# The start of a decoder layer: order of projections, scratch stores, rows of maxima and input loads

## What was changed

Batch 0 is projected in the order of chunks 0, 2, 1, 3, and the store of each pair of chunks has a semaphore of its own, so that the stacks of the first two groups of heads can be loaded after the first pair. VectorE makes the second and third step of the split of batch 0, which GpSimd made before. Batch 1 is normalised after that; its last two projections stand between the first heads' maxima. In SyncE's program the stack loads of batch 0 are spread between other transfers, the rows of maxima of group 0 stand ahead of all x loads of batches 2 to 7, and the loads of batches 3 to 7 move into batch 0 of the loop. The small loads at the start are put in another order, with a semaphore for the three that the first projection needs.

```diff
...
 PARTS_Q = (0, 0, 0, 1, 1, 2)
 PARTS_K = (0, 1, 2, 0, 1, 0)
 NS = len(PARTS_Q)
+CHUNKS = (0, 2, 1, 3)
 KS_ROWS = NS * HD
 KM_ROWS = KS_ROWS + 2
 SC = 64
...
 
 
         x_in = [sem(f"x_in{i}") for i in range(B)]
-        w_in = sem("w_in")
+        w_in = sem("w_in"); w_first = sem("w_first")
         init = sem("init"); ones_in = sem("ones_in")
         bn_done = sem("bn_done"); mv_done = sem("mv_done")
         rstd_done = sem("rstd_done"); norm_done = sem("norm_done"); xb_done = sem("xb_done")
         tr_done = sem("tr_done"); xnT_done = sem("xnT_done")
         qkmm_done = sem("qkmm_done"); qk_done = sem("qk_done"); q1_done = sem("q1_done")
         r1_done = sem("r1_done"); q2_done = sem("q2_done"); q3_done = sem("q3_done")
-        scr_out = sem("scr_out"); stack_in = [sem(f"stack_in{g}") for g in range(NG)]
+        scr_out = [sem(f"scr_out{i}") for i in range(2)]
+        stack_in = [sem(f"stack_in{g}") for g in range(NG)]
         vmm_done = sem("vmm_done"); v_done = sem("v_done")
         mx_ready = sem("mx_ready"); max_done = sem("max_done")
         tm_done = sem("tm_done"); m1_done = sem("m1_done"); m2_done = sem("m2_done")
...
 
         @block.sync
         def _(sp):
-            for b in range(2):
+            def batch_load(b):
                 sp.dma_start(xs[:, b * TB:(b + 1) * TB, :], x[b].rearrange("(t p) d -> p t d", p=P)
                              ).then_inc(x_in[b], 16)
+
+            batch_load(0)
+            for dst, src in ((ident[:], ident_d), (wqk[:], wqk_t), (bqks[:], bqk)):
+                sp.dma_start(dst, src).then_inc(w_first, 16)
+            batch_load(1)
             for dst, src in (
-                (ident[:], ident_d),
-                (wqk[:], wqk_t), (bqks[:], bqk),
                 (wv[:], wv_t),
-                (wp[:], wp_t),
                 (bvs[:], bv.partition_broadcast(P)), (bps[:], bp.partition_broadcast(P)),
-                (const[:], const_d), (wr[:], wr_t), (tri_f[:], tri_d),
+                (tri_f[:], tri_d), (const[:], const_d),
+                (wp[:], wp_t), (wr[:], wr_t),
             ):
                 sp.dma_start(dst, src).then_inc(w_in, 16)
 
-            def scratch_out(a, par, c):
-
-                sp.wait_ge(q3_done, 4 * a + c + 1)
+            def scratch_out(a, par, i):
+
+                sp.wait_ge(q3_done, 4 * a + i + 1)
                 apart(sp)
-                if c == 0 and not (isinstance(a, int) and a < 2):
+                if i == 0 and not (isinstance(a, int) and a < 2):
                     for g in range(NG):
                         sp.wait_ge(stack_in[g], 16 * 2 * NS * (a - 1))
                 apart(sp)
+                c = CHUNKS[i]
                 sp.dma_start(scratch[par, :, c].rearrange("n p s -> p n s"), parts[:, :, c, :]
-                             ).then_inc(scr_out, 16)
+                             ).then_inc(scr_out[i // 2], 16)
 
             def stack_load(a, par, g):
 
+                if g % 2 == 0:
+                    sp.wait_ge(scr_out[g // 2], 32 * (a + 1))
+                    apart(sp)
                 if g == 0:
-                    sp.wait_ge(scr_out, 64 * (a + 1))
-                    apart(sp)
                     if not (isinstance(a, int) and a < 2):
                         sp.wait_ge(s_ready, 64 * (a - 1))
                     apart(sp)
...
                     turned_store(b - 2)
                 if nxt:
                     stack_load(b + 1, 1 - par, 1)
+                if isinstance(b, int) and b == 0:
+                    for a in range(3, B):
+                        batch_load(a)
                 if prv:
                     context_load(b - 1)
                 max_rows(b, par, 2)
...
                     scratch_out(b + 2, par, 3)
 
 
+            for i in range(3):
+                scratch_out(0, 0, i)
+            stack_load(0, 0, 0)
+            scratch_out(0, 0, 3)
+            stack_load(0, 0, 1)
             sp.wait_ge(tri_set, 1)
             for i in range(2):
                 sp.dma_start(KS[i][KS_ROWS:KM_ROWS], tri[:, 1, :]).then_inc(ones_in, 16)
-            for c in range(4):
-                scratch_out(0, 0, c)
-            for g in range(NG):
-                stack_load(0, 0, g)
-            for c in range(4):
-                scratch_out(1, 1, c)
-            for b in range(2, B):
-                sp.dma_start(xs[:, b * TB:(b + 1) * TB, :], x[b].rearrange("(t p) d -> p t d", p=P)
-                             ).then_inc(x_in[b], 16)
+            stack_load(0, 0, 2)
+            for i in range(4):
+                scratch_out(1, 1, i)
             max_rows(0, 0, 0)
+            stack_load(0, 0, 3)
+            batch_load(2)
             batch(0, 0)
             batch(1, 1)
             with sp.Fori(0, 2) as i:
...
                 mm.then_inc(tr_done, 1)
                 return xnT_done, KD * a + k + 1
 
-            def project_qk(a, c, prev):
+            def project_qk(a, i, prev):
                 pe.wait_ge(xnT_done, KD * (a + 1))
                 misc_free(prev)
+                c = CHUNKS[i]
                 for k in range(KD):
-                    mm = pe.matmul(projected(a, c)[:], wqk[:, k, c * P:(c + 1) * P],
+                    mm = pe.matmul(projected(a, i)[:], wqk[:, k, c * P:(c + 1) * P],
                                    xnT[0][:, k, :],
                                    start=(k == 0), stop=(k == KD - 1))
                 mm.then_inc(qkmm_done, 1)
-                return qk_done, 4 * a + c + 1
+                return qk_done, 4 * a + i + 1
 
             def project_v(a, i, prev):
                 misc_free(prev)
...
                         in_end = context_values(b - 1, 1, in_end)
                 return in_mid, in_end
 
-            pe.wait_ge(w_in, 16 * 10)
+            pe.wait_ge(w_first, 16 * 3)
             used = [None, None]
-            for a in range(2):
-                for k in range(KD):
-                    used[k % 2] = transposes(a, k, used[k % 2])
-                for c in range(4):
-                    used[c % 2] = project_qk(a, c, used[c % 2])
-                if a == 0:
-                    for i in range(2):
-                        used[i % 2] = project_v(0, i, used[i % 2])
-            in_mid, in_end = used
+            for k in range(KD):
+                used[k % 2] = transposes(0, k, used[k % 2])
+            for i in range(4):
+                used[i % 2] = project_qk(0, i, used[i % 2])
+            pe.wait_ge(w_in, 16 * 7)
+            for i in range(2):
+                used[i % 2] = project_v(0, i, used[i % 2])
+            for k in range(KD):
+                used[k % 2] = transposes(1, k, used[k % 2])
+            for i in range(2):
+                used[i % 2] = project_qk(1, i, used[i % 2])
             for m in range(AHEAD):
                 for _ in max_scores(0, 0, m):
                     pass
+                if m < 2:
+                    used[m % 2] = project_qk(1, 2 + m, used[m % 2])
+                    in_mid, in_end = used
                 if m == 4:
                     in_end = turn_max(0, 0, in_end)
             last = in_mid, in_end
...
                     act.wait_ge(vmm_done, 2 * a)
                 act.activation(xnT[0][:, k, :], projected(a, k)[:], ACT.Copy).then_inc(xnT_done, 1)
 
-            def copy_qk(a, c):
-                act.wait_ge(qkmm_done, 4 * a + c + 1)
-                if not (isinstance(a, int) and a == 0 and c < 2):
-                    act.wait_ge(r1_done, 4 * a + c - 1)
-                act.activation(qk[:, c % 2, :], projected(a, c)[:], ACT.Identity,
+            def copy_qk(a, i):
+                act.wait_ge(qkmm_done, 4 * a + i + 1)
+                if not (isinstance(a, int) and a == 0 and i < 2):
+                    act.wait_ge(r1_done, 4 * a + i - 1)
+                c = CHUNKS[i]
+                act.activation(qk[:, i % 2, :], projected(a, i)[:], ACT.Identity,
                                bias=bqks[:, c:c + 1]).then_inc(qk_done, 1)
 
-            def second_part(a, c):
-                act.wait_ge(r1_done, 4 * a + c + 1)
+            def second_part(a, i):
+                act.wait_ge(r1_done, 4 * a + i + 1)
                 if not (isinstance(a, int) and a == 0):
-                    act.wait_ge(scr_out, 64 * a)
-                act.activation(parts[:, 1, c, :], rest[:, c % 2, :], ACT.Copy).then_inc(q2_done, 1)
+                    act.wait_ge(scr_out[i // 2], 32 * a)
+                act.activation(parts[:, 1, CHUNKS[i], :], rest[:, i % 2, :], ACT.Copy
+                               ).then_inc(q2_done, 1)
 
             def copy_o(b, g):
                 act.wait_ge(pv_done, SLOTS * b + TB * (g + 1))
...
                     if prv and s == 14:
                         copy_probs(b - 1)
 
-            for b in range(2):
-                act.wait_ge(x_in[b], 16)
+            act.wait_ge(x_in[0], 16)
             norm(0)
-            act.wait_ge(w_in, 16 * 10)
+            act.wait_ge(w_first, 16 * 3)
             for a in range(2):
                 for k in range(KD):
```

(111 more changed lines are left out.)

## The program it belongs to

```python
x = x + attn(layernorm(x))          # 16 heads of 16, softmax, output projection
x = x + xattn(layernorm(x), ctx)    # one head, 64 context rows
x = x + ffn(layernorm(x))           # router with 8 experts, top 2, and a shared expert

def attn(x, qkv_w, qkv_b, proj_w, proj_b):
    qkv = einsum('bsd,ed->bse', x, qkv_w) + qkv_b
    q, k, v = split into 16 heads of 16
    p = softmax(q @ k.T / sqrt(16))
    return einsum('bse,de->bsd', p @ v, proj_w) + proj_b
```

## Where the time went without the edit

| Quantity | Value |
|---|---|
| Time, median of 3 runs | 998.96 us (997.87 to 999.01) |
| Time of the profiled execution | 996.2 us |
| Span of the profiled execution | 994.4 us |
| TensorE, busy share of the span | 87% |
| VectorE | 68% |
| ScalarE | 60% |
| GpSimd | 26% |
| Granted TensorE clock, 30 to 40 us | 1.00 |
| 40 to 50 us | 0.54 |
| 50 to 80 us | 0.50 |
| 80 to 100 us | 0.95 |
| DMA, mean busy share, 0 to 10, 30 to 40 us | 0.81, 0.55 |
| 40 to 50, 50 to 60, 60 to 70, 70 to 80 us | 0.97, 1.16, 1.08, 0.56 |

### One profiled run, no edit

The page is one execution under the profiler, slowest core; times in us unless marked ns, Lnnn a source line. Parts: engine busy times, 40 slices in busy tenths (PEclk is TensorE's granted clock), DMA queues, the critical chain, the costliest instruction groups (busy, mean ns, idle before and its releaser), DMA issues.

```text
span 994.4 us, 20451 instructions
## 1 busy us (share of the span) xinstructions
PE 866.7 (87%) x5232; PEld 514.6 (52%) x5233; DVE 680.4 (68%) x1656; ACT 600.7 (60%) x1355; POOL 262.4 (26%) x253
## 2 busy tenths in 40 slices
PE   5639999989999998999999999986249999979996
PEld 2202424435444443443543533445248999979995
DVE  5447778777878877878778788724655555546775
ACT  4205676666676576567667567665136666667772
POOL 4600131220250151142134030030520000025775
PEclk9858999999999999999999999995569999999998
DMA  3691132133233133223325325010233444434554
GB/s 123 138 257 36 56 99 72 38 96 72 52 123 78 45 113 90 52 76 109 79 69 145 92 70 200 3 44 27 106 123 123 127 129 129 132 115 132 174 173 129
DMA packets 91707, 100.49 MB, mean 101 GB/s; under 512 B 14822, under 2 KB 85606, under 8 KB 91366
## 3 DMA queue, kind: packets, MB, share of 16 engines
q1 hardware_dynamic: 85478, 82.70, 29.5%
q0 software_dynamic: 6144, 16.79, 5.5%
HBM read 59.26 MB, written 39.85 MB: 100 GB/s over the span
## 4 chain that ended last, share of the span: by engine, by line
PE 54%; DVE 9%; issue 7%; ACT 4%; DMA 3%; POOL 2%; DVEq 1%; ACTq 0%; POOLq 0%; SPq 0%
PE bank L799 16%; PE bank L546 6%; PE bank L614 6%; PE bank L601 6%; PE bank L521 3%; DVE mneg L1282 3%; PE bank L582 2%; PE bank L810 2%; DMA got<-y_rows,result_now 2%; PE bank L531 2%; PE bank L665 2%; PE bank L837 2%; PE bank L635 2%; PE bank L654 1%; PE bank L623 1%
## 5 line engine op out<-in xcount | busy, mean ns | idle before, releaser
L1282 DVE TENSOR_REDUCE mneg<-bank 128x1 f32<-128x512 f32 x512 | 335.8, 683 | 121.7 <-PE bank L546 120.0
L1027 ACT ACTIVATE probs<-bank 128x512 f32<-128x512 f32 x512 | 284.5, 602 | 222.7 <-PE bank L601 221.5
L546 PE MATMUL bank<-KS,QS 96*128 96x512 bf16 x512 | 203.6, 398 | 21.9 <-DVE mneg L1282 14.8
L601 PE MATMUL bank<-QS,KS 98*128 98x512 bf16 x512 | 196.3, 386 | 18.8 <-DMA QS<-mparts 14.8
L614 PE MATMUL bank<-probs,VO 128*32 128x512 f32 x1024 | 137.8, 610 | 6.3 <-ACT o_sb L973 5.8
L601 PEld LDWEIGHTS bank<-QS,KS 98*128 98x128 bf16 x512 | 50.6, 99 | 155.3 <-ACT probs L1027 74.7
L1933 POOL DMA_INDIRECT got<-y_rows,result_now x64 | 74.4, 1163 | 184.8 <-issue 174.2
L546 PEld LDWEIGHTS bank<-KS,QS 96*128 96x128 bf16 x512 | 50.1, 98 | 114.2 <-DVE mneg L1282 87.3
L1876 POOL DMA_INDIRECT x_rows<-xn,rows_i x64 | 66.7, 1042 | 35.7 <-DVE rows_i L1494 19.1
L1866 POOL TENSOR_TENSOR rstd<-var,minus_half 128x4 f32<-128x4 f32 x16 | 16.4, 1023 | 207.6 <-DVE var L1345 207.6
L799 PE MATMUL bank<-w,xT 128*128 x432 | 71.1, 300 | 0.0
(11 more groups left out here) (138 smaller groups left out, 1252.1 us busy)
## 6 DMA issues: line engine op xcount, KB each, us to landing
qk_parts<-parts SPq DMA_DIRECT2D x32, 384.0 KB, 2.5
QS<-qk_parts SPq DMA_DIRECT2D x192, 64.0 KB, 3.0
KS<-qk_parts SPq DMA_DIRECT2D x192, 64.0 KB, 3.1
xt<-x_rows SPq DMA_DIRECT2D x72, 128.0 KB, 2.0
y_rows<-yt SPq DMA_DIRECT2D x72, 128.0 KB, 1.9
xs<-in_x SPq DMA_DIRECT2D x8, 512.0 KB, 7.6
x_turned<-xrT SPq DMA_DIRECT2D x8, 512.0 KB, 3.1
xs<-x_turned SPq DMA_DIRECT2D x16, 256.0 KB, 4.3
```

Source lines behind the costliest of these rows:

```text
L546: pe.matmul(bank[4 + n % 2][:], QS[par][0:KS_ROWS, m, q * P:(q + 1) * P], KS[par][0:KS_ROWS, m, :], start=True, stop=True).then_inc(mx_rea ...
L601: pe.matmul(bank[n % NSB][:], KS[par][0:KM_ROWS, h, kb * P:(kb + 1) * P], QS[par][0:KM_ROWS, h, :], start=True, stop=True).then_inc(s_read ...
L1027: act.activation(probs[:, s % 2, j, :], bank[(GH * s + j) % NSB][:], ACT.Exp, scale=HD ** -0.5).then_inc(exp_done, 1)
L1282: dve.tensor_reduce(mneg[:, g % 2, m % GH * TB + q:m % GH * TB + q + 1], bank[4 + n % 2][:], AX.X, ALU.max, negate=True).then_inc(max_done, 1)
```

## On the chip

The kernel now needs 0.96% less time.

| | before | after |
|---|---|---|
| Median time, the two timed together | 998.41 us | 988.97 us |
| Ratio, 95% interval | | 0.9904 (0.9886 to 0.9921) |
| Time and span of the profiled execution | 996.2, 994.4 us | 989.03, 987.2 us |
| First maxima on TensorE | 40.82 us | 40.90 us |
| First score | 75.26 us | 64.73 us |

The kernel became 9.4 us faster. The shift is made before the first score, where it is 10.5 us, and is 9.6 us at slot 4; at the last of the eight stores of the turned rows it is still 9.7 (702.1 against 692.4). The spans of the two profiled executions differ by only 7.2 us, because the part behind that store, where neither kernel was changed, took 292.3 us before and 294.8 after. Over all the traces of this case that part takes 289.3 to 294.8 us; why it varies stays open.

A forecast was written before the change was run, and what follows sets the result against it. The prediction took a chain, not an engine, to hold the kernel where the change acts. First score 11.3 us earlier, 1 us given back: 998.96 - 11.3 + 1 = 988.7 us, between 984 and 994.

The forecast's parts named there:

- The wait for the rows of maxima vanishes: Before the first score: rows sent ahead of the x loads remove TensorE's whole second wait, about 14 us.
- The first maxima hardly move: Batch 0's first maxima on TensorE: at 40.5 us against 40.82, behind batch 1's normalisation and two projections.
- The half clock: Batch 1's first two projections, after a TensorE pause: first maxima at 42 us at half clock, otherwise 38.6.
- The price of the interleaved projections: First maxima to first score: 2 to 4 us for two projections between the maxima, on top of 20.4 us.
- The charge for the five x loads inside batch 0: In batch 0, ahead of group 2's rows of maxima: x loads mostly fit into earlier slots, 1 us given back.
- The strongest way to the other side: Five x loads hold group 2's rows 14.78 us, the start wins only 11.3: about 1002.4 us; chance of slower 0.03.
- the halves: Start of batch 0, projected and loaded in two halves: first stack near 36 us, but first maxima only at 40.5.

## Looking back

### Why the prediction was right, and what it did not separate

**What set the gain.** The main cause of the 9.4 us is SyncE's order: the first rows of maxima no longer stand behind 3 MB of x loads. With only the x loads of the old kernel moved behind those rows, and VectorE's wait for them moved along, the first score came at 64.4 us instead of 75.3, and the kernel took 983.8 us against 997.2. With the 12 stack loads of the last group of heads moved behind the rows as well, and the projections left as they were, the first score came at 61.6 and the kernel took 981.3 us, against 987.9 for the full change beside it. So the order of the transfers gives more than the change, and the rest of the change (the order of the projections, the split on VectorE, batch 1's later normalisation, the order of the small loads) gives part of it back.

**The wait for the rows of maxima vanishes: right.** The prediction took away the whole wait of TensorE ahead of the first score, about 14 us. TensorE had stood for 14.78 us, until 75.26, for the rows to land; after the change it does not wait. The rows took 6.3 to 8.3 us from issue to landing behind the x loads, 4.5 to 4.9 behind the last stack loads and the stores, 2.6 to 2.7 with those stack loads moved away too, and 1.7 to 1.8 in the full change. The Trainium skill, "DMA: Bandwidth & Descriptors", section "Queues, rings and completion order", says that each DMA engine takes the descriptors of a ring in order. These landings agree. The prediction took "the x loads" for the whole of that queue. With only these moved, the first score still waited 3.55 us for the rows; with the last group's stack loads behind them too, it did not wait. So the place of those stack loads is part of the gain.

**The first maxima hardly move: right.** Predicted 40.5 us, measured 40.90, against 40.82 before; a second execution of the same kernel had 39.70. Batch 1's statistics were put at about 27 and its first projection 8 us behind them; they came at 26.92 and 8.2 us apart. Splitting batch 0 into halves brought the first stack loads forward from 31.85 to 27.15 us, but the first maxima stand behind batch 1's projections in TensorE's program, and those behind batch 1's normalisation, which VectorE now begins only at 26.92. With that normalisation put early again, the first maxima came at 36.0, then waiting for the stack, and the first score at 61.8. That kernel took 984.5 us, 12.7 below the kernel before beside it, where the full change won 9.4 and 9.2; the intervals overlap.

**The half clock: the mechanism was right.** The prediction put the first maxima between 38.6 and 42 us, by whether TensorE's clock is full or half after its pause. After a pause of 5.42 us the granted clock was 0.52 from 30 to 40 us, and two chunks took 5.90 us. With TensorE kept busy through the pause by matmuls whose result nobody reads, the clock was 1.00, and the same two took 3.70. The clock then fell later, among the maxima, and the other two projections took 2.7 us more, so nothing of it was kept. The Trainium skill, "TensorE: Matmul & The Clock Gate", section "What's actually happening", gives an idle array half the pulses of 2.4 GHz, that is 1.2 GHz; the 0.50 and 1.00 of the traces are these two levels.

**The price of the interleaved projections: too small, and a base too large.** From the first maxima to the first score the prediction had 20.4 us and 2 to 4 more for the two projections put between the maxima, 23.5 in its sum. Measured were 23.8 (40.90 to 64.73), and 24.9 in a second execution (39.70 to 64.63). Without those projections, with only the order of transfers changed, it takes 19.5 (42.15 to 61.63). So the price is 4.3 to 5.4 us, and the base was 0.9 too large; the two errors nearly cancel. The first score came at 64.73 where 64 was forecast: 10.5 us won instead of 11.3.

**The charge for the five x loads inside batch 0: wrong in its place.** One microsecond was charged because the rows of maxima of the third group of heads would meet the x loads of batches 3 to 7. The loads were issued from 82.1 to 85.0, those rows only at 91.0, when their maxima were ready; they landed in 1.8 us, and TensorE did not wait. What was given back there instead was 0.9 us (10.5 at the first score, 9.6 at the statistics of batch 2). The trace shows no wait of TensorE for a transfer in that stretch, but a late clock: it returned to 1.00 between 72 and 74 us, about 9 us behind the first score, against about 7 in the kernel before (75.26 to about 82).

In a second execution of the same kernel the clock returned between 68 and 70, and those statistics started at 81.19 instead of 82.20. But there TensorE waited 1.33 us for the rows of the second group of heads, which were ready at 72.8 and issued only at 75.1, behind stack loads and one x load that the new order puts there. In the first execution, with the late clock, these maxima were ready only at 75.0, when SyncE was free. So a collision of the kind that the prediction priced does exist, one group earlier than it said. When the clock comes back differs between executions; what stands ahead of these rows comes from the order.

**The strongest way to the other side**, the five x loads holding the third group's rows as long as the first group's had been held, 14.78 us, which gives 1002.4 us, did not occur.

So 988.7 against 988.97 us is close partly by luck. At the first score 11.3 us were forecast and 10.5 came; the 1.0 charged for a collision that did not happen was matched by 0.9 lost where the clock came back late; and the kernel before took 998.41 us beside the change, 0.55 less than the time the sum started from. What the prediction missed in kind is that it summed the change as one. It saw that the halves bring next to nothing and the interleaving costs some microseconds, but did not say that the order of transfers without them would be the faster kernel.

### What to carry to other kernels

A few kilobytes that release a chain belong ahead of every bulk load in the issuing engine's program, and ahead of any small loads not needed yet: here two moves in one engine's program, with another engine's wait moved to match, took 16 us out of 997. Then look at what the moved loads stand in front of now. Before splitting a stage to start it sooner, see what else stands in front of the consumer in its own program; stack loads issued 4.7 us earlier bought nothing at the first maxima while the consumer's engine had to wait for another stage's normalisation. And price such parts one at a time, for a net gain can hide a part that loses.

### What the runs showed of the hardware

The granted clock stayed at 0.50, the lower of its two levels, among the early maxima of the kernel before, where the rows show TensorE busy for 8.43 of 10 us (50 to 60). In the full change it was 1.00 from 40 to 50 us and fell again among the maxima (0.66 from 50 to 60). In both it came back to 1.00 only in the slots behind the first score, and not at a fixed distance from it: about 9 us later in one execution of the full change, about 4 in another. Windows of the first, and then of the second:

```profile
70.00:72.00 2.00, 2.00 (x10) 0.32 (x10) 0.69 (x1) 0.27 (x1) 0.00 (x0) 0.50 1.02 323
72.00:74.00 2.00, 2.00 (x7) 0.72 (x6) 0.91 (x2) 1.20 (x2) 0.00 (x0) 0.56 1.19 155
74.00:76.00 2.00, 2.00 (x13) 0.44 (x12) 1.97 (x5) 1.08 (x2) 0.00 (x0) 1.00 1.17 142
```

```profile
66.00:68.00 2.00, 2.00 (x6) 0.57 (x5) 1.68 (x3) 1.33 (x3) 0.00 (x0) 0.50 0.20 61
68.00:70.00 2.00, 2.00 (x13) 0.51 (x11) 1.79 (x4) 1.58 (x3) 0.00 (x0) 0.82 0.44 132
70.00:72.00 2.00, 1.98 (x12) 0.61 (x8) 1.31 (x3) 1.22 (x3) 0.00 (x0) 1.00 0.97 284
```

SyncE's own time for an issue was longer where more was queued: 0.43 us for a 512 KB load early in the full change, 5.08 us for six with group 3's stack loads kept out of the way, and 7.41 us for the same six behind all stack loads, 2.6 us for the longest of them. So in these traces the transfers already queued delayed also the engine that issues the next one. What in the queue does this was not tested.
